# A gated two-layer attention and mixture kernel: another order of the work up to the first experts, and eight weight-staging slots in place of four

**Trace summary.** The page is one execution under the profiler, slowest core; times in us unless marked ns, Lnnn a source line. Parts: engine busy times, 40 slices in busy tenths (PEclk is TensorE's granted clock), DMA queues, the critical chain, the costliest instruction groups (busy, mean ns, idle before and its releaser), DMA issues.

```text
span 254.0 us, 5250 instructions; the slowest of 8 cores (249.0 to 254.0 us)
## 1 busy us (share of the span) xinstructions
PE 220.0 (87%) x2134; PEld 146.3 (58%) x2134; DVE 152.9 (60%) x292; ACT 124.2 (49%) x211; POOL 65.6 (26%) x75
## 2 busy tenths in 40 slices
PE   0468877973999999999999998988998699999994
PEld 0345645662755544544445644675998544799751
DVE  5556899999245175346689567669797426243221
ACT  2357879985326522330687877346485500121100
POOL 2026958779313320001001510000057300000000
PEclk9999998586579999999999999999999979999999
DMA  5609999920000095110287541063320000100001
GB/s 88 184 6 286 284 309 326 359 99 3 0 0 3 0 282 216 30 53 1 98 252 237 191 154 66 3 248 108 145 83 3 3 0 3 41 4 3 3 0 41
DMA packets 8207, 26.74 MB, mean 105 GB/s; under 512 B 2278, under 2 KB 2662, under 8 KB 7032
## 3 DMA queue, kind: packets, MB, share of 16 engines
q1 hardware_dynamic: 7752, 26.37, 32.0%
q10 hardware_dynamic: 432, 0.04, 0.1%
HBM read 25.88 MB, written 0.52 MB: 104 GB/s over the span
## 4 chain that ended last, share of the span: by engine, by line
PE 56%; DVE 27%; ACT 6%; DMA 5%; issue 4%; POOL 0%; SPq 0%; DVEq 0%; ACTq 0%; POOLq 0%
PE pM L1310 22%; PE pM L1404 11%; PE pO L1318 8%; DVE qst L799 6%; DVE w_big L766 3%; DMA x<-in_x 3%; PE pO L1287 2%; DMA stage<-in_weights 2%; PE pT L1346 2%; PE pT L1219 2%; PE pR L1231 2%; ACT p L543 2%; DVE qT L783 2%; ACT p_hi L540 2%; DVE acc L917 1%
## 5 line engine op out<-in xcount | busy, mean ns | idle before, releaser
L420 POOL TENSOR_TENSOR p_lo<-p,p_hi 128x512 f16<-128x512 f32 x44 | 55.6, 1276 | 72.4 <-ACT p L543 72.1
L1310 PE MATMUL pM<-w,hid 128*128 128x512 f32 x128 | 63.1, 619 | 0.0
L1404 PE MATMUL pM<-hid,w_big 128*128 128x128 f16 x768 | 45.3, 219 | 2.1 <-DVE y L948 1.0
L1404 PEld LDWEIGHTS pM<-hid,w_big 128*128 128x128 f16 x768 | 43.4, 98 | 4.2 <-DVE y L948 1.7
L799 DVE TENSOR_REDUCE qst<-pR 128x2 f16<-128x512 f32 (+1 forms) x48 | 29.1, 644 | 10.2 <-PE pR L1231 8.8
L1310 PEld LDWEIGHTS pM<-w,hid 128*128 128x128 f32 x128 | 23.0, 194 | 19.5 <-issue 18.8
L540 ACT ACTIVATE p_hi<-pK 128x512 f16<-128x512 f32 x44 | 26.8, 609 | 14.8 <-PE pK L1252 10.3
L1219 PE MATMUL pT<-ident,qst 128*128 128x128 f16 x128 | 17.0, 241 | 14.4 <-DVE qT L783 7.9
L543 ACT ACTIVATE p<-pK 128x512 f32<-128x512 f32 x44 | 26.9, 611 | 0.0
L396 POOL TENSOR_TENSOR rstd<-mean_var,minus_half 128x1 f32<-128x1 f32 x8 | 4.8, 598 | 75.5 <-DVE mean_var L753 75.5
L1219 PEld LDWEIGHTS pT<-ident,qst 128*128 128x128 f16 x128 | 9.2, 102 | 23.1 <-DVE qst L799 13.4
(11 more groups left out here) (155 smaller groups left out, 320.3 us busy)
## 6 DMA issues: line engine op xcount, KB each, us to landing
stage<-in_weights SPq DMA_DIRECT2D x28, 512.0 KB, 4.9
w<-in_whole SPq DMA_DIRECT2D x9, 1024.0 KB, 19.4
x<-in_x SPq DMA_DIRECT2D x2, 256.0 KB, 7.0
w_kv<-in_w_kv SPq DMA_DIRECT2D x1, 512.0 KB, 7.9
out<-x SPq DMA_DIRECT2D x2, 256.0 KB, 2.0
sel<-in_sel SPq DMA_DIRECT2D x1, 320.0 KB, 4.0
ctx<-in_ctx SPq DMA_DIRECT2D x1, 128.0 KB, 3.2
ident<-in_ident SPq DMA_DIRECT2D x1, 64.0 KB, 7.3
```

Source lines behind the costliest of these rows:

```text
L420: pool.tensor_tensor(p_lo[:, u % P_SLOTS], p32[:, u % RAW_SLOTS], p_hi[:, u % P_SLOTS], ALU.subtract).then_inc(plo_ok, 1)
L1310: pe.matmul(to[:, 0:w.shape[-1]], cols[:, k, :], w[:, k, :], start=(k == 0), stop=False)
L1404: ins = pe.matmul(to[:, j * P:(j + 1) * P], weight[kind, m][:, q, k, j * P:(j + 1) * P], hid[:, st, p, k, :], start=(k == 0 and j == 0 and ...
```

**Timings so far.**

| what | value |
|---|---|
| median of 3 runs | 254.23 us |
| the profiled execution's own time | 255.79 us |
| its span on the slowest core | 254.0 us (249.0 to 254.0 over the cores) |
| TensorE (PE) busy | 220.0 us, 87% |
| VectorE (DVE) busy | 152.9 us, 60% |
| ScalarE (ACT) busy | 124.2 us, 49% |
| GpSimd (POOL) busy | 65.6 us, 26% |
| moved by DMA | 26.74 MB |

**Reference program.**

```python
def reference(x, ctx_512, g_xattn, g_ffn, ...):
    # 32 query heads of 16, 8 key heads of 16, keys = values = context, softmax over 256
    x = x + tanh(g_xattn[0]) * _L0_xattn_ref(_layernorm(x), ctx_512, ctx_512)
    # 8 experts of 512x512, all computed, gelu, the best two weighted, then out_w
    x = x + tanh(g_ffn[0]) * _L0_ffn_ref(_layernorm(x), router_w, router_b, expert_w, expert_b, out_w, out_b)
    # 16 heads of 32, Wq, Wkv_expand, causal, Wout
    x = x + tanh(g_xattn[1]) * _L1_xattn_ref(_layernorm(x), ctx_512, Wq, Wkv_expand, Wout)
    # silu(gate) * up with 2048 inner columns, then down
    return x + tanh(g_ffn[1]) * _L1_ffn_ref(_layernorm(x), w_gate_up, w_down)
```

**Patch.** The first half of x is loaded ahead of the context, and the masks, router and selection matrices behind the biases. ScalarE writes four of the six pieces of the first attention's key matrix, VectorE two (it wrote all six); the third and fourth blocks of turned keys are copied out by VectorE in steps 0 and 1 (ScalarE copied all four). The four splits inside the first attention move behind experts 4 to 7 of the first half, and pieces 4 and 5 to the first expert of the second half. The experts start at step 11 and come in quarters: one before and one after the middle of steps 11 to 15, two and two in step 16, one and one in step 17. The second layer's key matrix is built in the place of `w_wout`, where it was built in that of the last expert weights, so all whole weights are loaded without a wait. The stage has eight slots.

```diff
-W_SLOTS = 4
+W_SLOTS = 8
...
-FIRST_EXPERT = 13
+FIRST_EXPERT = 11
+
+QUARTERS = {i: (1, 1) for i in range(FIRST_EXPERT, UNITS0)} | {UNITS0: (2, 2), UNITS0 + 1: (1, 1)}
+QUARTER_STEPS = [i for i, counts in QUARTERS.items() for _ in range(sum(counts))]
+KEYS1_AT = {FIRST_EXPERT - 1: 0} | {QUARTER_STEPS[KC * e]: e for e in range(1, G1)}
+EXPERT_DONE = {e: QUARTER_STEPS[KC * e + KC - 1] for e in range(len(QUARTER_STEPS) // KC)}
...
-    kst1 = w_big[:, NE - 1].rearrange("p a k n -> p (a k n)").rearrange("p (c h r) -> p c h r", c=ST, r=P)
...
+    kst1 = w_wout[:, :, :, :].rearrange("p a k n -> p (a k n)").rearrange("p (c h r) -> p c h r", c=ST, r=P)
...
-    for i, n in ((6, 0), (7, 1), (8, 2), (11, 3)):
-        split_at(("step", i), n)
-    split_at(("expert", 0, 6), 4)
-    split_at(("expert", 0, 7), 5)
+    split_at(("expert", 0, 4), 0)
+    split_at(("expert", 0, 5), 1)
+    split_at(("expert", 0, 6), 2)
+    split_at(("expert", 0, 7), 3)
+    split_at(("expert", 1, 0), 4, 5)
...
+            x_t = a["x"].rearrange("(s p) e -> s p e", p=P)
+            sp.dma_start(x[:, 0, :], x_t[0]).then_inc(x_in[0], 16)
             sp.dma_start(ctx[:, :, :], a["ctx"].rearrange("(c p) l -> p c l", p=P)).then_inc(ctx_in, 16)
-            for st in range(ST):
-                sp.dma_start(x[:, st, :], a["x"].rearrange("(s p) e -> s p e", p=P)[st]).then_inc(x_in[st], 16)
+            sp.dma_start(x[:, 1, :], x_t[1]).then_inc(x_in[1], 16)
...
-            for k in range(4):
+            for k in range(len(WHOLE)):
                 whole_load(k)
-                stage_load(k)
-            for k in range(4, NE - 1):
-                whole_load(k)
-            whole_load(NE)
-            sp.wait_ge(m_done, M_AT["keys1", G1 - 1] + 1)
-            whole_load(NE - 1)
-            for n in range(4, len(WEIGHTS)):
+            for n in range(len(WEIGHTS)):
                 stage_load(n)
...
+            act.wait_ge(kst0_zero, 1)
+            for r in range(2):
+                for part in range(2):
+                    keys0_high(r, R0 * r + D0 * part)
             act.wait_ge(q0_const, 1)
             q0_high(0)
-            for k in range(4):
+            for k in range(2):
                 keys0_out(k)
...
+            def expert_quarters(i, at):
+                for _ in range(QUARTERS.get(i, (0, 0))[at]):
+                    e, ks = next(quarters)
+                    if ks[0] == 0 and 0 < e < G1:
+                        keys1(e)
+                    if ks[0] == 0 and e == 0:
+                        route(0)
+                    expert(0, e, ks)
...
-                if i >= FIRST_EXPERT:
-                    expert(0, i - FIRST_EXPERT, range(2))
+                expert_quarters(i, 0)
...
-                if i >= FIRST_EXPERT:
-                    expert(0, i - FIRST_EXPERT, range(2, KC))
-                if 0 <= i - (FIRST_EXPERT - 1) < G1:
-                    keys1(i - (FIRST_EXPERT - 1))
+                expert_quarters(i, 1)
+            for e, ks in quarters:
+                if e < 5:
+                    expert(0, e, ks)
+            turn_rows(("hid", 3))
             expert(0, 5)
-            turn_rows(("hid", 3))
             expert(0, 6)
             expert(0, 7)
```

More of the change, by code:

```diff
@@ L77 @@
            + [("down", m) for m in (0, 1, 3)] for h in range(2)]
-W_SLOTS = 4
+W_SLOTS = 8
 W_AT = {name: n for n, name in enumerate(WEIGHTS)}
-M_ORDER = ([("keys0", 1), ("keys0", 2), ("keys0", 3), ("ctx",), ("k", 0), ("k", 1), ("v", 0), ("v", 1)]
+M_ORDER = ([("keys0", k) for k in range(4)] + [("ctx",), ("k", 0), ("k", 1), ("v", 0), ("v", 1)]
            + [("keys1", 0), ("route", 0)] + sum(([("expert", 0, e), ("keys1", e + 1)] for e in range(G1 - 1)), [])
@@ L90 @@
 M_AT = {name: n for n, name in enumerate(M_ORDER)}
-T_ORDER = [("keys0", 0), ("q1", 0), ("q1", 1), ("q2", 0), ("q1", 2)]
+T_ORDER = [("q1", 0), ("q1", 1), ("q2", 0), ("q1", 2)]
 STEPS0 = UNITS0 + 2
-FIRST_EXPERT = 13
+FIRST_EXPERT = 11
[3 more added lines that the diff above has]
+EXPERT_DONE = {e: QUARTER_STEPS[KC * e + KC - 1] for e in range(len(QUARTER_STEPS) // KC)}
 T_EXTRA = {FIRST_EXPERT - 1: [("hid", 2)]}
@@ L244, in build @@
     stage_in = [sem(f"stage{k}_in") for k in range(W_SLOTS)]
-    w_hi_ok, w_scaled = sem("w_hi_ok"), sem("w_scaled")
+    w_hi_ok = sem("w_hi_ok")
     w_ok = [sem(f"w{k}_ok") for k in range(W_SLOTS)]
@@ L249, in build @@
     cx_hi, cx_lo, kst0_zero, kst0_const = sem("cx_hi"), sem("cx_lo"), sem("kst0_zero"), sem("kst0_const")
+    kst0_hi = sem("kst0_hi")
     kst0_ok, vst0_ok = sem("kst0_ok"), sem("vst0_ok")
@@ L272, in build @@
     ROWS_AT = {name: n for n, name in enumerate(ROWS_ORDER)}
-    RAW = [("expert", 0, e) for e in range(UNITS0 - FIRST_EXPERT)] + [("expert", 1, 4), ("expert", 1, 5)]
+    RAW = [("expert", 0, e) for e, i in EXPERT_DONE.items() if i < UNITS0] + [("expert", 1, 4), ("expert", 1, 5)]
     def turned_bank(name):
@@ L293, in h_part @@
         return hT[:, part, KC * m:KC * m + KC, :].rearrange("p k t -> p (k t)")
-    POOL_LO = set()
-    POOL_LO_AT = {n: k for k, n in enumerate(sorted(POOL_LO))}
     SPLITS = {}
@@ L325, in weight_free @@
         name = WEIGHTS[n][0]
+        if name == "wout":
+            engine.wait_ge(m_done, M_AT["keys1", G1 - 1] + 1)
         if name[0] in ("gate", "up"):
@@ L345, in _ @@
         def _(sp):
+            x_t = a["x"].rearrange("(s p) e -> s p e", p=P)
+            sp.dma_start(x[:, 0, :], x_t[0]).then_inc(x_in[0], 16)
             sp.dma_start(ctx[:, :, :], a["ctx"].rearrange("(c p) l -> p c l", p=P)).then_inc(ctx_in, 16)
-            for st in range(ST):
-                sp.dma_start(x[:, st, :], a["x"].rearrange("(s p) e -> s p e", p=P)[st]).then_inc(x_in[st], 16)
+            sp.dma_start(x[:, 1, :], x_t[1]).then_inc(x_in[1], 16)
             sp.dma_start(ident32[:, :], a["ident32"]).then_inc(ident32_in, 16)
             sp.dma_start(w_kv[:, :, :], a["w_kv"]).then_inc(kv_in, 16)
[L351 to L356, removed]
+            sp.dma_start(g_raw[:, 0:2], a["g_xattn"].partition_broadcast(P)).then_inc(gates_in, 16)
+            sp.dma_start(g_raw[:, 2:4], a["g_ffn"].partition_broadcast(P)).then_inc(gates_in, 16)
             sp.wait_ge(bias_zero, 1)
@@ L363, in _ @@
                              a["L0_ffn_router_b"].rearrange("(a n) -> a n", a=1)).then_inc(bias_in, 16)
+            sp.dma_start(rw[:, :, :], a["L0_ffn_router_w"].rearrange("(k p) e -> p k e", p=P)).then_inc(router_in, 16)
+            sp.dma_start(ramp[:, :], a["ramp"].partition_broadcast(P)).then_inc(router_in, 16)
+            sp.dma_start(sel[:, :, :], a["sel"]).then_inc(sel_in, 16)
+            for name in ("big_ident", "mask_row", "mask_key"):
+                to = {"big_ident": big_ident, "mask_row": mask_row, "mask_key": mask_key}[name]
+                sp.dma_start(to[:, :], a[name]).then_inc(masks_in, 16)
             def stage_load(n):
@@ L397, in deviation @@
                                    ALU.pow).then_inc(rstd_ok, 1)
[L399 to L414, removed]
             def weights_low(n):
@@ L436, in _ @@
             pool.memset(extras0[:, 1, :, :, :, 1], LIFT0).then_inc(q0_const, 1)
+            pool.memset(bias_raw, 0.0).then_inc(bias_zero, 1)
             pool.wait_ge(consts_ok, 1)
-            for k in range(ST):
-                deviation(k)
+            deviation(0)
             pool.memset(vst0[:, :, :, 0, D0:], 1.0)
@@ L445, in _ @@
             ins.then_inc(vst0_ok, 1)
[L446 to L458, removed]
+            pool.memset(kst1[:, :, :, 3 * D1:], 0.0).then_inc(kst1_zero, 1)
@@ L459, in _ @@
+            pool.wait_ge(kst1_zero, 1)
+            pool.memset(kst1[:, :, :, 3 * D1:3 * D1 + EXTRAS], 1.0).then_inc(kst1_const, 1)
+            pool.memset(vst1[:, :, :, 0, D1:], 1.0)
+            pool.memset(vst1[:, :, :, 1, D1:], 0.0).then_inc(vst1_const, 1)
+            deviation(1)
+            for i in range(UNITS0):
+                weights_low(i)
+                if i == KV0 + 1:
                     deviation(2)
+                if i == KV0 + 3:
                     clear_q1(0)
-                splits("step", i)
@@ L462, in _ @@
-                if i == UNITS0:
-                    deviation(3)
+            deviation(3)
             clear_q1(1)
-            for e in range(6, NE):
-                splits("expert", 0, e)
             deviation(4)
[L468 to L475, removed]
+            for n in range(G1):
+                weights_low(UNITS0 + n)
@@ L476, in _ @@
             deviation(5)
             deviation(6)
[L478 to L485, removed]
+            for n in range(G1):
+                weights_low(UNITS0 + G1 + n)
             deviation(7)
@@ L519, in keys0_out, with keys0_high @@
                 half, r = divmod(k, 2)
[L520 to L525, removed]
+                keys_out(("keys0", k), kT0[:, r, 4 * half:4 * half + 4, :])
+            def keys0_high(r, at):
```

(119 more changed lines are left out.)

**Forecast.** The prediction took VectorE and ScalarE to bound 44 to 57 us, slow, part-idle TensorE 57 to 70, and full TensorE 70 to 127. Terms 4 + 4 + 1 + 1.5 - 1 = 9.5 us gave 244.5 us, range 239.5 to 249.5.

**Effect.** The kernel now needs 2.7% less time.

The changed kernel takes 247.22 us (median of 4 runs, 246.21 to 248.45) against 254.28 us for the kernel before in the same session. The ratio is 0.9728, with a 95% interval of 0.9665 to 0.9792: some 7 us less. The profiled execution took 248.45 us, with spans of 243.0 to 246.5 us over the cores.

The account below looks back on a forecast made before the run.

Parts of the forecast that it names:

- the four splits: First attention: splits leaving VectorE and ScalarE, 1.49 and 2.10 us of VectorE each in the chain, were to win 4 us.
- the experts at step 11: First attention, 57 to 70 us: experts started at step 11 fill TensorE's idle time, 8.50 of 13 us busy; 4 us.
- the clock of their quarters: Just after that stretch: four quarters took 3.62 us, later 1.82 us; spreading them over steps bound elsewhere wins 1 us.
- the start: Kernel start: x first shortens the 6.65 us wait, but later context and ScalarE's four more pieces leave only 1.5 us.
- delay later on: Second half's first experts: three splits now stand before the low part of the next query rows; 1 us lost.
- the way to the other side: Steps 10 and 11: first half's norm holds up TensorE, moved splits delay second-layer queries; 255.5 us, 0.03 slower by over 0.5%.
- the matmuls of 3.62 us four quarters: Just after the 57 to 70 us stretch: four expert quarters took 3.62 us, against 1.82 us five microseconds later.

**Why the prediction was right in its range and wrong in its parts.**

The change was forecast at 244.5 us, within 239.5 to 249.5, and measured at 247.22 against 254.28 us. The direction and the range held. The sum was 4 us for the four splits, 4 for the experts at step 11, 1 for the clock of their quarters, 1.5 for the start, less 1 us of delay later on. Measured, the splits gave 5.1 us, the start 3.4 to 4.1, the early experts with their clock took 2.0 and the delay did not come: 6.5 to 7.2 us against the 7.1 us of the whole change. That 9.5 us was not further off is in part luck: the 7 us too much for the early experts and their clock were offset by 4.0 to 4.7 us too little for the splits, the start and the delay.

**The main cause.** The gain comes from the stretch up to about 60 us, in which TensorE does not set the pace, and two things shorten it: the earlier start and the splits (of weights into a high and a low f16 part) taken off VectorE and ScalarE. The changed kernel with its whole start put back took 251.30 us, 4.1 us more (by the ratios to the kernel before, 0.9863 and 0.9728, 3.4 us). With the experts at their old steps, moving the four splits out is worth 5.1 us (5.6 by the ratios): 250.33 us with them inside the first attention, 245.22 without. The early expert quarters then take 2.0 us back (3.3 by the ratios), from 245.22 to 247.22 us. The other end fits: the kernel of 250.33 us differs from the kernel before, 254.94 us in the same session, by the new start, GpSimd's earlier clearing of two matrices and the eight slots in the main, and is 4.6 us faster.

**The start, put at 1.5 us, was worth 3.4 to 4.1.** The step "x first ends the wait for x sooner, but the context lands later and ScalarE has four more pieces to write" kept too little. The first row maxima began at 9.8 us in place of 13.6, medians over the cores, and the shift has three parts. VectorE's first operation on x began at 3.8 us in place of 6.5. The statistics of the second half and the clearing of the bias, 0.61 and 0.27 us in the chain of the old start, went behind the first maxima, and with them the way from the low part of the queries to the first scores fell from 2.47 to 2.01 us. The copy of the second block of turned queries went behind them too, and the way from the first scores to the first maxima fell from 1.47 to 0.62 us. Putting back the order of x and context, VectorE's key pieces and ScalarE's copies of turned keys moved the first operation on x to 5.6 us, the first maxima to 11.5 us and the total to 248.05 us; so the order of the two loads is the largest single part, 1.8 us at the start. In the total this run alone is not clear of noise.

**The splits, put at 4 us, were worth 5.1 us, but only where the experts start late.** With the quarters from step 11 in place, putting the splits back cost 1.3 us (248.48 us). By the ratios it was 0.7 us, with overlapping intervals. The prediction added the two parts as if they were independent; the four kernels with and without each show that they are not. With the splits left in, starting the experts early gained 1.8 us (250.33 to 248.48 us); with the splits gone, it cost 2.0 us.

**The early experts, put at 4 us plus 1 us for the clock, cost 2 us: this is the step that failed.** "Experts that start at step 11 fill TensorE's idle time" took 8.50 busy us in 13 for room that any work could use. In the chain of waits that idle time lies behind VectorE, whose split of 2.10 us at 60.07 stands in it, and once the splits were gone most of it went by itself: with the experts from step 13 and no splits, TensorE was busy 9.36 of 10 us from 50 to 60 us on core 0, at a clock of 0.84; with the splits put back, and the experts still from step 13, it was 7.50 us at 0.67. To start the experts two steps earlier, the first half's division, sum, statistics and norm had to come in one row ahead of the row maxima of unit 12 (the 13th of the first attention's 16 groups). These began 7.3 us after those of unit 11 in the changed kernel (42.0 and 49.3), against 5.3 us with the experts late, where the norm stands two steps later. TensorE had only 5.95 us of work in the 9 us from 41 to 50 us:

```profile
41.00:50.00 9.00, 5.95 (x111) 4.80 (x109) 7.21 (x16) 6.22 (x14) 5.39 (x6) 0.88 1.02 321
50.00:60.00 10.00, 6.93 (x44) 4.81 (x45) 4.29 (x8) 2.57 (x6) 3.34 (x3) 0.50 0.39 144
```

(windows of the changed kernel, core 5). Behind it the granted clock was 0.50, the lower of the two levels, 1.2 GHz, and the first two expert quarters ran at 1.91 and 1.81 us in place of 0.86. The Trainium skill, TensorE: Matmul & The Clock Gate, section "HAM oscillation — how this bites in real kernels", describes short stretches of matmuls between waits that each run at the lower clock; this trace agrees, with waits for VectorE in place of its waits for DMA. Putting the norm alone back to its early place, with late experts, lengthened the way from the maxima of unit 11 to the second half's router from 52.7 to 54.6 us, against 55.0 in the changed kernel (medians over cores 4 to 7). So the wait for the norm is most of the price, 1.9 of 2.3 us, although in that run the first expert quarters ran at the full clock. What the quarters at the lower clock add to it, 0.4 us at most by these medians, is not shown apart from the noise. The prediction had named this norm as the way to the other side, but gave it no term in the sum.

The prediction also misread a row: it called the matmuls of 3.62 us four quarters, but an expert is eight matmuls, so the four were half an expert, two quarters. Its 1 us for the clock was drawn from that row.

**The delay of the second layer's queries, put at 1 us, did not come.** From the second router to the turn of the first half's attention it is 46.2 us before (104.0 to 150.2) and 45.7 us after (96.9 to 142.6), with two more splits in that stretch. The eight slots brought nothing: with four the changed kernel took 246.98 us.

**What the prediction left out:** step 3 of the first attention. From the maxima of unit 5 to those of unit 6 it took 7.8 us before and 5.8 us after. The change also moved GpSimd's clearing of the second key and value matrices from step 2 to ahead of step 0. Of VectorE's three f16 copies in step 3 two took 1.25 and 1.22 us and the last 0.73 us; now each takes 0.28 us, as GpSimd no longer subtracts beside them. With GpSimd's clearing put back into step 2 they took 1.24, 1.23 and 0.73 us again and the step 7.1 us. What this is worth in the total is open: in that run the loss was gone by the row maxima of unit 11; on core 5 TensorE's granted clock was 1.00 on the way there, against 0.77 in the changed kernel. The Trainium skill, SBUF — State Buffer, section "SBUF: two separate sides", says that VectorE's two-port operations and GpSimd lock each other out of a shared pair of ports for a whole instruction; the 0.28 and 1.24 us agree with it.

**What to carry to other kernels.**

Idle time of TensorE in a row of busy shares is not room for other work as long as another engine makes it: take the work off that engine first, and look again before work is pulled forward into the gap. If pulling it forward needs a serial chain (here a norm) ahead of the engine's next task, the wait for the chain can cost more than the gap was worth. Two parts of a change that act on the same stretch are priced by runs with and without each, since here the splits were worth 5.1 us in one setting and 1.3 us in the other.

**What was not expected of the hardware.**

The same f16 copy of 128x512 on VectorE took 0.28 us alone and 1.24 us beside GpSimd's subtraction, a factor of over four, while VectorE's operation on PSUM between them took 0.68 and 0.69 us in both cases.
